# Node tiles normalised in the first loop of a graph kernel, edge rows summed per node by 0/1 matrices in the second

## The diff under test

The first layer now scatters into `delta_table`, and the first loop finishes node tiles as it goes: four steps behind the edges, a tile of x and its deltas are loaded, centred (ScalarE, 16 row operations in two halves), added, normalised, and stored in `x1_table`. Tiles left over at the end of the loop go one after the other, and only then do the second loop's gathers start.

The second loop gathers finished rows of 256 bytes from `x1_table`, adds the node number as a 65th column, and stores them in the order of the sorted edges in `edge_rows`. A tile of 2048 nodes is 16 blocks of 128 nodes. For each block, a window of 128 sorted rows is loaded from the place where the block begins, one DMA with an address read from a table; VectorE makes a 0/1 matrix (row belongs to node), TensorE multiplies it with the window, and the sum goes through the weights, the bias, the relu and the last normalisation straight to the output. SyncE loads 16 windows of each of the first twelve tiles, and 10 of each later one, where ScalarE loads the other six. The scatter into `g_table`, the second loop's scan and the second pass over tiles are gone. New code at the loop's seam finds where each block begins. Blocks of more than 128 edges are done again at the end, in visits one by one; there is at least one visit, whatever the data. The flags of the second loop's scan are no longer loaded.

```diff
--- before
+++ after
...
-RG = 4
 AHEAD = 6
-L1_AHEAD = 3
+STORE_LAG = 2
 STEPS = GROUPS // PER
...
+SP_WINDOWS = 10
+ALL_SP = 12
...
-    node_rows = nc.dram_tensor("node_rows", (N_PAD, 2, FEAT), F32, kind="Internal").ap()
+    delta_table = nc.dram_tensor("delta_table", (N_PAD, FEAT), F32, kind="Internal").ap()
     x1_table = nc.dram_tensor("x1_table", (N_PAD, FEAT), F32, kind="Internal").ap()
-    g_table = nc.dram_tensor("g_table", (N_PAD, FEAT), F32, kind="Internal").ap()
+    edge_rows = nc.dram_tensor("edge_rows", (ROWS, WROW), F32, kind="Internal").ap()
     flags = nc.dram_tensor("flags", (3, P * COLS), F32, kind="Internal").ap()
...
+        def sp_windows(t):
+            return TROWS if t < ALL_SP else SP_WINDOWS
...
+            def tile_load(i, tile):
+                sp.dma_start(x_in[i % RT], x[tile_rows(tile), :].rearrange("(p c) f -> p c f", p=P)).then_inc(tile_in[i % RT], 16)
+                sp.dma_start(d_in[i % RT], delta_table[tile_rows(tile), :].rearrange("(p c) f -> p c f", p=P)).then_inc(tile_in[i % RT], 16)
...
+            def left_load(i, tile, parts=P):
+                sp.wait_ge(left_dve, i * LD + L_ADDED)
+                sp.dma_start(x_in[0][0:parts], x[tile_rows(tile, parts), :].rearrange("(p c) f -> p c f", p=parts)).then_inc(left_in, 16)
+                sp.dma_start(d_in[0], delta_table[tile_rows(tile), :].rearrange("(p c) f -> p c f", p=P)).then_inc(left_in, 16)
...
+            def window(t, c):
+                row = sp.value_load(starts[0:1, t * TROWS + c:t * TROWS + c + 1], min_val=0, max_val=EDGES)
+                sp.dma_start(win[t % 2][:, c, :], edge_rows[bass.ds(row, P), :]).then_inc(win_sp[t % 2], 16)
+            sp.wait_ge(need_ready, 1)
+            for t in range(STEPS):
+                if t >= 2:
+                    sp.wait_ge(agg_psum, QUARTERS * (t - 1))
+                    sp.wait_ge(z_ready, t - 1)
+                stored = sp.value_load(need[0:1, t:t + 1], min_val=16, max_val=16 * STEPS)
+                sp.wait_ge(rows_out, stored)
+                sp.sem_inc(sp_stands, 1)
+                for c in range(sp_windows(t)):
+                    window(t, c)
+                sp.dma_start(x1_in[t % 2], x1_table[tile_rows(t), :].rearrange("(p c) f -> p c f", p=P)).then_inc(win_sp[t % 2], 16)
...
                 l0_scatter(g)
-            for g in range(GROUPS - RD, GROUPS):
-                pool.wait_ge(scattered[g % RD], landed(g, RD))
...
-                    pool.wait_ge(y_ready, s - RN + 1)
+                    pool.wait_ge(rows_out, 16 * (s - RN + 1))
...
-            def l1_scatter(s):
-                pool.wait_ge(g_ready, s + 1)
-                for n in range(PER):
-                    for t in range(chunks_of(s * PER + n)):
-                        scatter(g_delta[s % RG][:, n * TILES + t, :], g_table, N_PAD - 1, g_idx[:, s * PER + n, t:t + 1],
-                                l1_scattered[s % RG])
-            for s in range(L1_AHEAD):
-                l1_gather(s)
-            pool.wait_ge(g0_out, 16 * STEPS)
-            pool.wait_ge(g_idx_ready, 1)
-            for s in range(STEPS):
-                if s + L1_AHEAD < STEPS:
-                    l1_gather(s + L1_AHEAD)
-                l1_scatter(s)
+                    for t in range(TILES):
+                        gather(near[s % RN][:, n, t, 0:FEAT], x1_table, dst_idx[:, s * PER + n, t:t + 1], l1_gathered[s % RN])
+                pool.tensor_copy(near[s % RN][:, :, :, FEAT], node_at[:, s * PER:(s + 1) * PER, :]).then_inc(coded, 1)
+            def l1_keep(s):
+                pool.wait_ge(l1_gathered[s % RN], 16 * STEP_CHUNKS * (s // RN + 1))
+                pool.wait_ge(coded, s + 1)
+                if s >= 1:
+                    pool.wait_ge(rows_out, 16 * s)
+                pool.dma_start(edge_rows[s * STEP_ROWS:(s + 1) * STEP_ROWS, :].rearrange("(n p t) w -> p n (t w)", n=PER, p=P),
+                               near[s % RN].rearrange("p n t w -> p n (t w)")).then_inc(rows_out, 16)
+            for s in range(STEPS + STORE_LAG):
+                if s < STEPS:
+                    l1_gather(s)
+                if s >= STORE_LAG:
+                    l1_keep(s - STORE_LAG)
...
+            def centre(at, h, ready):
+                for k in range(TROWS // 2):
+                    c = h * (TROWS // 2) + k
+                    ins = act.activation(xc_p[:, k, :], x_in[at][:, c, :], ACT.Identity, bias=xneg[:, c:c + 1])
+                ins.then_inc(ready, 1)
+            def tile_centre(i, h):
+                if h == 0:
+                    act.wait_ge(xneg_ready, i + 1)
+                else:
+                    act.wait_ge(y_ready, 2 * i + 1)
+                centre(i % RT, h, xc_ready)
+            def tile_finish(i):
+                act.wait_ge(y_ready, 2 * i + 2)
+                act.activation(ysq, y, ACT.Square).then_inc(ysq_ready, 1)
+                act.wait_ge(yvar_ready, i + 1)
+                act.activation(ystd[:], yvar[:], ACT.Sqrt, bias=eps[:, 0:1], scale=1.0 / FEAT).then_inc(ystd_ready, 1)
...
+            def add_rows(t, q):
+                Q = t * QUARTERS + q
+                pe.wait_ge(hot_ready, 2 * t + q // 2 + 1)
+                if Q >= 2:
+                    pe.wait_ge(agg_kept, Q - 1)
+                for k in range(QBLOCKS):
+                    c = q * QBLOCKS + k
+                    ins = pe.matmul(p_feat[q % 2][:, k * P:(k + 1) * P], win[t % 2][:, c, 0:FEAT], hot[t % 2][:, c, :],
+                                    start=True, stop=True)
+                ins.then_inc(agg_psum, 1)
+            def weigh(t, q):
+                pe.wait_ge(agg_kept, t * QUARTERS + q + 1)
+                if t >= 1 and q % 2 == 0:
+                    pe.wait_ge(gz_ready, 2 * (t - 1) + q // 2 + 1)
+                for k in range(QBLOCKS):
+                    c = q * QBLOCKS + k
+                    ins = pe.matmul(gp[:, c, :], aggr[:, c * P:(c + 1) * P], w_t[:], start=True, stop=True)
+                ins.then_inc(g_psum, 1)
             pe.wait_ge(delta_ready, GROUPS)
...
+                if t >= 1:
+                    weigh(t - 1, 3)
+                add_rows(t, 1)
+                weigh(t, 0)
+                add_rows(t, 2)
+                weigh(t, 1)
+                add_rows(t, 3)
+                weigh(t, 2)
+            weigh(STEPS - 1, 3)
...
-            def l0_centre(s, first=False):
-                dve.wait_ge(x_in, (s + 1) * 16)
-                dve.tensor_reduce(xsum[:], x_tile, AX_X, ALU.add).then_inc(xsum_ready, 1)
-                dve.wait_ge(xsum_ready, s + 1)
-                dve.tensor_scalar(xmean, xsum[:], 1.0 / FEAT, None, ALU.mult).then_inc(xmean_ready, 1)
-                dve.wait_ge(xmean_ready, s + 1)
-                if not first:
-                    dve.wait_ge(x_out, s * 16)
...
+            def tile_sum(i):
+                dve.wait_ge(tile_in[i % RT], (i // RT + 1) * 32)
+                dve.tensor_reduce(xsum[:], x_in[i % RT], AX_X, ALU.add).then_inc(xsum_ready, 1)
+                dve.wait_ge(xsum_ready, i + 1)
+                dve.tensor_scalar(xneg[:], xsum[:], -1.0 / FEAT, None, ALU.mult).then_inc(xneg_ready, 1)
+            lower_rows, upper_rows = slice(0, TROWS // 2), slice(TROWS // 2, TROWS)
+            def tile_add(i, h):
+                rows = upper_rows if h else lower_rows
+                dve.wait_ge(xc_ready, 2 * i + h + 1)
+                dve.tensor_tensor(y[:, rows, :], xc_p, d_in[i % RT][:, rows, :], ALU.add).then_inc(y_ready, 1)
+            def tile_scale(i):
+                dve.wait_ge(ysq_ready, i + 1)
+                dve.tensor_reduce(yvar[:], ysq, AX_X, ALU.add).then_inc(yvar_ready, 1)
+                dve.wait_ge(ystd_ready, i + 1)
+                dve.reciprocal(yrstd, ystd[:]).then_inc(yrstd_ready, 1)
+                dve.wait_ge(yrstd_ready, i + 1)
+                if i >= 1:
+                    dve.wait_ge(x1_out, 16 * i)
+                dve.tensor_tensor(x1, y, rows_b(yrstd), ALU.mult).then_inc(x1_ready, 1)
...
+            def l0_dve(s, first=False, i=None):
+                if s < STEPS:
+                    for n in range(PER):
+                        l0_pick(s, n)
+                if i is not None:
+                    tile_sum(i)
+                if s < STEPS:
+                    for n in range(PER):
+                        l0_scan(s, n, first)
+                if i is not None:
+                    tile_add(i, 0)
+                if s < STEPS:
+                    for n in range(PER):
+                        l0_delta(s, n)
+                if i is not None:
+                    tile_add(i, 1)
+                    tile_scale(i)
...
+            def left_tile(i):
+                dve.wait_ge(left_in, (i + 1) * 32)
+                dve.tensor_reduce(xsum[:], x_in[0], AX_X, ALU.add).then_inc(left_dve, 1)
...
+            def l1_rel(t):
+                at = t % 2
+                dve.wait_ge(win_sp[at], 16 * sum(1 + sp_windows(k) for k in range(at, t + 1, 2)))
+                if sp_windows(t) < TROWS:
```

(240 more changed lines are left out.)

740 lines of the change are left out of this document (398 added, 342 removed).

## The computation

```python
# setup: src even over 0..99999; dst skewed towards 0; x (100000, 64), edge_attr_32 (50000, 32), f32
def _L0_gnn_ref(x, edge_index, edge_attr, u, batch, W1, b1, W2, b2):
    row = edge_index[0]
    seg_sum = jax.ops.segment_sum(edge_attr, row, num_segments=N)
    seg_max = jax.ops.segment_max(edge_attr, row, num_segments=N)
    cnt = jax.ops.segment_sum(jnp.ones((edge_attr.shape[0], 1), edge_attr.dtype), row, num_segments=N)
    seg_mean = seg_sum / jnp.maximum(cnt, 1.0)
    seg_max = jnp.where(cnt > 0, seg_max, 0.0)
    h = jnp.concatenate([seg_sum, seg_max, seg_mean, u[batch]], axis=1)
    h = jax.nn.relu(h @ W1 + b1)
    return h @ W2 + b2

def _L1_gnn_ref(x, edge_index, W, b):
    row, col = (edge_index[0], edge_index[1])
    aggr = jax.ops.segment_sum(x[col], row, num_segments=x.shape[0])
    return jax.nn.relu(aggr @ W.T + b)

edge_index = jnp.stack([src, dst])
x = _layernorm(x + _L0_gnn_ref(x, edge_index, edge_attr_32, ...), axis=-1)
x = _layernorm(x + _L1_gnn_ref(x, edge_index, L1_gnn_W, L1_gnn_b), axis=-1)
```

## The kernel as it stood

| what | value |
|---|---|
| median of three runs | 2214.82 us (2213.46 to 2215.52) |
| profiled execution | 2214.91 us, span 2212.8 us |
| busy | GpSimd 1528.2 us (69%), VectorE 1373.5 (62%), TensorE matmul 761.7 (34%), ScalarE 438.8 (20%) |
| GpSimd by 40 slices | 0007777777777777777777777777777777777772 |
| 600 to 1100 us (first loop) | GpSimd 381.34 of 500.00 us busy, VectorE 279.81, DMA share 0.45 |
| 1250 to 1700 us (second loop) | GpSimd 342.69 of 450.00 us busy, VectorE 295.74, DMA share 0.60 |
| last scatter of the first loop, first gather of the second | 1174.74 us, 1177.86 us |

### One profiled run, no edit

One profiled execution on the slowest core, in us unless ns is written; L12 is line 12 of the kernel. 1 busy time (PEld: TensorE's weight loads), 2 busy tenths in 40 slices (PEclk: granted clock), 3 DMA queues, 4 the chain that ended last, 5 costly groups with the idle time before them and its releaser, 6 DMA issues.

```text
span 2212.8 us, 14766 instructions
## 1 busy us (share of the span) xinstructions
PE 761.7 (34%) x2631; PEld 516.6 (23%) x2631; DVE 1373.5 (62%) x2174; ACT 438.8 (20%) x611; POOL 1528.2 (69%) x1572
## 2 busy tenths in 40 slices
PE   0114644444444454444442323223223222322330
PEld 0002322222222222222221222122122222222220
DVE  8577765565565565555553666666666666675673
ACT  0001111111111111111012222322332232232232
POOL 0007777777777777777777777777777777777772
DMA  6497964434444444443444465566566566656653
GB/s 115 143 275 188 227 159 131 131 102 124 131 108 118 131 115 110 131 125 102 130 114 135 160 211 200 193 220 210 182 211 211 187 211 213 205 191 207 202 185 138
DMA packets 328120, 364.08 MB, mean 165 GB/s; under 512 B 240086, under 2 KB 251240, under 8 KB 321548
## 3 DMA queue, kind: packets, MB, share of 16 engines
q1 hardware_dynamic: 162328, 225.66, 31.2%
q10 hardware_dynamic: 115644, 77.78, 12.5%
q0 software_dynamic: 50048, 59.64, 11.4%
HBM read 206.68 MB, written 161.57 MB: 166 GB/s over the span
## 4 chain that ended last, share of the span: by engine, by line
POOL 60%; issue 21%; DVE 7%; DMA 3%; another core or an unknown queue 3%; PE 2%; ACT 2%; POOLq 1%; DVEq 0%; SPq 0%; ACTq 0%
POOL ring L525 31%; POOL node_rows L529 16%; POOL g_table L529 13%; DMA ring<-node_rows,dst_idx 2%; DVE K L912 1%; DVE K L913 1%; POOLq L529 1%; PE p_rows L818 1%; PE wide L762 1%; DVE KT L912 1%; PE wide L811 0%; DVE pair_tile L1128 0%; DVE KT L913 0%; ACT wide L672 0%
## 5 line engine op out<-in xcount | busy, mean ns | idle before, releaser
L525 POOL DMA_INDIRECT ring<-edge_pairs,pair_idx x391 | 378.1, 967 | 286.6 <-ACT pair_idx L624 167.7
L529 POOL DMA_INDIRECT node_rows<-ring,row_idx x391 | 389.0, 995 | 119.0 <-issue 118.7
L525 POOL DMA_INDIRECT ring<-node_rows,dst_idx x391 | 372.3, 952 | 121.0 <-issue 118.6
L844 PE MATMUL p_feat<-ident,pair_tile 128*64 128x128 f32 x392 | 92.5, 417 | 621.8 <-DVE pair_tile L1143 621.8
L811 PE MATMUL wide<-feats,w 96*128 96x512 f32 x196 | 203.3, 1141 | 188.4 <-DVE feats L1061 188.4
L529 POOL DMA_INDIRECT g_table<-K,g_idx x199 | 196.8, 989 | 60.6 <-issue 60.6
L529 POOL DMA_INDIRECT g_table<-KT,g_idx x192 | 189.8, 989 | 58.6 <-issue 58.3
L851 PE MATMUL p_rows<-w_t,aggr 64*128 64x64 f32 x784 | 180.0, 421 | 104.4 <-DVE aggr L1154 104.4
L804 PE MATMUL p_feat<-ident,ring 128*32 128x128 f32 x392 | 101.3, 414 | 319.8 <-DVE ring L1037 319.8
L844 PEld LDWEIGHTS p_feat<-ident,pair_tile 128*64 128x64 f32 x392 | 61.0, 168 | 640.3 <-issue 629.6
L851 PEld LDWEIGHTS p_rows<-w_t,aggr 64*128 64x128 f32 x784 | 170.8, 327 | 126.7 <-DVE aggr L1154 126.7
(11 more groups left out here) (161 smaller groups left out, 1439.7 us busy)
## 6 DMA issues: line engine op xcount, KB each, us to landing
pair_tile<-node_rows SPq DMA_DIRECT2D x49, 1024.0 KB, 6.9
node_rows<-c_tile SPq DMA_DIRECT2D x49, 512.0 KB, 3.6
g_table<-g_tile ACTq DMA_DIRECT2D x49, 512.0 KB, 3.5
node_rows<-pair_tile ACTq DMA_DIRECT2D x49, 512.0 KB, 6.6
x_table<-pair_tile SPq DMA_DIRECT2D x49, 512.0 KB, 3.1
pair_tile<-x_table SPq DMA_DIRECT2D x49, 512.0 KB, 6.9
pair_tile<-g_table SPq DMA_DIRECT2D x49, 512.0 KB, 8.4
pair_tile<-in_x SPq DMA_DIRECT2D x48, 512.0 KB
```

Of the source, the lines that this page charges most:

```text
L525: pool.indirect_dma_start(out=target, out_offset=None, in_=table, in_offset=bass.IndirectOffsetOnAxis(ap=at, axis=0)).then_inc(ready, 16)
L529: pool.indirect_dma_start(out=table, in_=source, in_offset=None, out_offset=bass.IndirectOffsetOnAxis(ap=at, axis=0), bounds_check=top, oo ...
L844: ins = pe.transpose(p_feat[n][:, t * P:(t + 1) * P], x1[:, n * TILES + t, :], ident[:])
```

## A guess before measuring

GpSimd bounds both loops before; afterwards VectorE rounds and SyncE loads alternate in the second. 2215 - 993 + 882 + 29 + 50 + 45 + 18 + 15 = 2261 us; predicted 2260, between 2040 and 2480.

## On the chip

Change in run time: +24.8%.

The changed kernel takes 2764.05 us (median, 2759.80 to 2765.98) against 2214.14 us of the kernel before beside it. The ratio is 1.2481, 95% interval 1.2461 to 1.2501: slower by a quarter, outside the range that was predicted. The profiled execution took 2759.8 us, its span is 2757.7 us.

A forecast was written before the change was run, and what follows sets the result against it.

The forecast's parts named there:

- VectorE's round: Second loop, per tile: seven passes over 1024 columns at 1.22 us, two over 512 and small ones, about 10 us.
- the turn-taking: Second loop: a tile costs a VectorE round and then a load, one after the other, 18 us a tile, 882 us.
- the price of a window: SyncE, second loop: a register load and a DMA issue, estimated at 0.4 us from the 0.30 us issue gap.
- the sum of 2261: Whole kernel: 2215 - 993 + 882 + 29 + 50 + 45 + 18 + 15 = 2261 us.
- The upper case of the prediction: Second loop: at 0.8 us a window on SyncE, the whole kernel would be near 2480 us.
- The 4 us for the transfer behind the issues: Second loop, per tile: a 512 KB transfer after ten window issues, landing in 3.1 to 6.9 us, say 4 us.
- the predicted 18: Second loop: us per tile, from a VectorE round of about 10 us, ten window issues and a 4 us transfer.
- The seam between the loops: 45 us for two tiles normalised one by one between the loops, and 15 us added in the first loop.
- GpSimd's second loop: It loses 391 scatters; its 391 pairs, about 993 us, could shrink to 49 steps and no longer set the pace.
- The 50 us until the first rows are stored: Around the second loop's tiles: 50 us added until the first rows are stored.
- The closing visit: At the kernel's end: the closing visit adds about 18 us.
- GpSimd's 12 us a step: Second loop: 49 GpSimd steps of some 12 us, each eight gathers, a copy and a store.

## Review

### Why the prediction was wrong in size

The predicted time was 2260 us, between 2040 and 2480, and slower was the likelier side at 0.55; measured were 2764 us.

**The main cause, and it had been named.** SyncE waits for z of tile t-2 (z is the sum of x1 and the layer's result, formed near the end of VectorE's round of work on a tile) before it loads the windows of tile t, and VectorE's next round opens with that tile, so the loads and the rounds take turns. With the wait moved behind the windows, and nothing else changed, the kernel took 2237.6 us instead of 2764.1: the turn-taking is 526 of the 550 us that the change lost. The prediction had this order right, and had read it from the diff alone.

**The step that failed: the price of a window.** The prediction put a register load and a DMA issue at 0.4 us, from the 0.30 us gap between two of GpSimd's indirect DMAs. It was 1.09 us. The gap of another engine, which reads no register between two DMAs, was no bound for it. For the 12 x 16 + 37 x 10 = 562 windows on SyncE, that is 562 x 0.69 = 388 us of the 503 us between the sum of 2261 and the measurement. That the time went there is shown by a run in which SyncE and ScalarE loaded their windows from rows fixed in the program, with no register read: a window at 0.47 us, and 2449.8 us in all (one execution), 314 us less. The two savings overlap: with both edits one execution took 2125 us, 639 less. The upper case of the prediction, 0.8 us, was still too low.

The Trainium skill, "DMA: Bandwidth & Descriptors", section "Latency and other measured facts", lists a floor of about 600 ns for `tensor_load`. This trace lies below it: SyncE's reads of window addresses (durations in ns, least, median, most) have a median of 0.27 us.

```profile
L556 SPq TENSOR_LOAD <-starts x562: 262/269/916, 1324.2 to 2695.8; - x188
```

Only with what hangs on the read, register arithmetic of 0.15 us and the gaps behind it, did leaving it out take 1.09 - 0.47 = 0.62 us off a window. The same page of the Trainium skill, section "Issuing engines are not separate DMA queues", calls the time to initiate a DMA "usually small relative to the DMA itself". Here it was not: ten issues took about 10.5 us, and x1, the last transfer, landed 3.6 us after its issue.

**VectorE's round** was put at 10 us, with seven passes over 1024 columns. Up to z, with six of them, it took 11.2 us, 2.2 of it a wait for TensorE's second product; the seventh ran beside the load. A table read of 0.6 us before the windows had been forgotten. The 4 us for the transfer behind the issues were nearly right (3.6). Together these are 6.9 + 1.2 + 0.6 - 0.4 = 8.3 of the 8.7 us by which a late tile (ten windows on SyncE) exceeded the predicted 18.

**The seam between the loops** was put at 60 us (15 in the first loop, 45 for two tiles) and is 101 us (1279.1 - 1177.9). In the first loop VectorE, which had waited 6.1 us a step for gathers, no longer waits for them at all. It runs at 21.1 us a step near the end and delivers the last sums late: GpSimd, which used to end with its scatters in one row, waits for them up to 11 us at a time and ends its scatters 28 us later than before. Then not two but five tiles remain, three of the plan's and two left over, one after the other at 12 to 20 us, and GpSimd stands 66.3 us waiting for the last of them. GpSimd's gathers of the second loop in the trace of the changed kernel, 1200 to 2758 us, with the idle time before them:

```profile
L623 POOL DMA_INDIRECT ring<-x_table,dst_idx x392 | 373.0, 952 | 185.1 <-issue 117.6 <-DMA x_table<-pair_tile 66.3 <-DMA edge_rows<-ring 1.2
```

The trace shows this; no run took it away.

**What was right:** GpSimd's second loop did shrink, to about 550 us, and gained nothing, because it was no longer what the end waited for. The 50 us until the first rows are stored were about 45 (first gather at 1279.1 us, first window issued at 1324.98). The closing visit, put at 18 us, was too short by 10: from VectorE's last tile at 2730.0 us to the end are 28.

**Why the change does not gain even without the turn-taking.** With the wait moved, the second loop with its end takes 956 us (first gather at 1278.2 us, the execution 2234.4 us) against 1037 before. So 81 us are won there, and 100 lost at the seam. The second loop could not come near GpSimd's 12 us a step, since TensorE has 15.2 us of f32 products per tile. The run with the wait moved and the addresses fixed shows it: TensorE's products wait for 0.1 of 400 us, a tile takes 15.2 us, and one execution 2125 us. The prediction had left TensorE out of the second loop altogether.

### What to carry to other kernels

When a load waits for the consumer to release one of its buffers, place the wait right before the transfer that overwrites that buffer, not ahead of all loads of the round; here one line was worth 526 us. Count DMA issues on an engine as work, above all with addresses from registers: here small loads with a register read each cost SyncE 1.09 us apiece, and six of them on ScalarE put off a copy that TensorE waited for. Before relieving one engine of half its work, add up the new work of every other engine per step: the next limit here was TensorE at 15.2 us a tile, only a quarter below the 20 us that was to be beaten.

### What the runs showed that was not expected

The granted clock of TensorE fell from 1.00 to about 0.50 (2.4 to 1.2 GHz) between 180 and 200 us of the profiled run, after a setup in which the engine was busy for only 18.6 of 175 us, and stayed there. It made no visible difference to these f32 products. The same matmul over 512 columns averages 1141 ns in the kernel before at 1.00 (first line) and in the changed one at 0.50 (second), both from 400 to 1000 us:

```profile
L811 PE MATMUL wide<-feats,w 96*128 96x512 f32 x116 | 120.3, 1141 | 109.7 <-DVE feats L1061 109.7
L970 PE MATMUL wide<-feats,w 96*128 96x512 f32 x115 | 119.5, 1141 | 148.5 <-DVE feats L1252 148.5
```

The profile models the ends of matmuls, so these durations alone prove little, but whole executions agree. Four of the changed kernel at mean clocks of 0.536, 0.746, 1.0 and 0.746 took 2759.8, 2763.8, 2764.3 and 2766.0 us. With the wait moved, where TensorE is busy for 93% of a stretch profiled at 0.50, two executions at a mean of 0.804 took 2234.4 and 2237.6 us, two at 1.0 took 2237.6 and 2239.6.

On ScalarE, a square root amid the first loop's other functions brings two table loads a step: 57 of 1.28 us each between 400 and 1000 us, where the kernel before had none. The load ahead of the square root runs beside a pass of VectorE (1.22 us) whose result the square root needs, and VectorE then waits 0.4 us a step for the root. The chain of work that ended last does pass through this load (ACT L768, 2% of the span); what it costs no run shows.
